# Signalling the variance of a layer norm on its own, and subtracting the mean of the statistics tile in the first norm

**Profiler page.** One profiled execution on the slowest core, in us unless ns is written; L12 is line 12 of the kernel. 1 busy time (PEld: TensorE's weight loads), 2 busy tenths in 40 slices (PEclk: granted clock), 3 DMA queues, 4 the chain that ended last, 5 costly groups with the idle time before them and its releaser, 6 DMA issues.

```text
span 549.0 us, 11692 instructions
## 1 busy us (share of the span) xinstructions
PE 530.6 (97%) x4064; PEld 505.8 (92%) x4064; DVE 491.6 (90%) x1191; ACT 418.2 (76%) x927; POOL 456.1 (83%) x574
## 2 busy tenths in 40 slices
PE   7899999999999999999999999999998999999993
PEld 7799999999999999999999999999998999999883
DVE  5998989989799898999899998998979988899877
ACT  6578797678968789596977879767896677965675
POOL 4898999979997899988999799997999878871264
PEclk9999999999999999999999999999999999999998
DMA  9823013240223301342032501324013210100004
GB/s 319 266 78 135 1 39 116 93 139 2 59 97 136 96 20 40 98 161 70 19 104 91 173 2 39 115 78 155 1 49 108 96 59 1 59 21 2 0 1 153
DMA packets 25258, 45.19 MB, mean 82 GB/s; under 512 B 3184, under 2 KB 3824, under 8 KB 25200
## 3 DMA queue, kind: packets, MB, share of 16 engines
q1 hardware_dynamic: 25056, 44.19, 24.5%
q10 hardware_dynamic: 144, 0.26, 0.1%
HBM read 36.05 MB, written 8.39 MB: 81 GB/s over the span
## 4 chain that ended last, share of the span: by engine, by line
PE 64%; DVE 26%; issue 4%; ACT 3%; POOL 3%; DMA 1%; POOLq 0%; DVEq 0%
PE pair L293 33%; PE ring L283 9%; PE ring L284 8%; PE ring L285 8%; DVE stats_ L1223 4%; DVE nod_lo L1263 3%; DVE P L1293 3%; DVE ring L1301 3%; PE ring L362 3%; DVE X L1307 2%; DVE alpha_lo L1241 2%; DVE nmean_ L1231 1%; DVE X L1254 1%; DVE powin_ L1230 1%; POOL xT_lo L981 1%
## 5 line engine op out<-in xcount | busy, mean ns | idle before, releaser
L947 POOL TENSOR_TENSOR rstd_<-powin_,minus_half 128x2 f32<-128x2 f32 (+1 forms) x124 | 104.2, 842 | 51.5 <-DVE nmean_ L1231 50.8
L668 ACT ACTIVATE X<-X,nmr_,rstd_ 128x256 f32<-128x256 f32 x190 | 102.6, 594 | 36.1 <-POOL nmr_ L964 35.9
L1223 DVE BATCH_NORM_STATS2 stats_<-X 128x6 f32<-128x512 f32 x128 | 89.7, 705 | 0.8
L585 ACT ACTIVATE fea_hi<-ring 128x512 fp32r<-128x512 f32 x96 | 55.9, 597 | 40.3 <-PE ring L285 33.1
L283 PE MATMUL ring<-adj_hi,nod_lo 128*128 128x256 f32 x256 | 74.1, 289 | 3.2 <-DVE nod_lo L1258 1.5
L283 PE MATMUL ring<-W_hi,fea_lo 128*128 128x256 f32 x256 | 71.9, 281 | 0.7 <-DVE fea_lo L1215 0.7
L1215 DVE TENSOR_TENSOR fea_lo<-ring,fea_hi 128x512 fp32r<-128x512 f32 x96 | 63.7, 681 | 9.8 <-ACT fea_hi L585 9.5
L284 PE MATMUL ring<-adj_lo,nod_hi 128*128 128x256 f32 x256 | 71.4, 279 | 0.0
L285 PE MATMUL ring<-adj_hi,nod_hi 128*128 128x256 f32 x256 | 71.4, 279 | 0.0
L285 PE MATMUL ring<-W_hi,fea_hi 128*128 128x256 f32 x256 | 71.2, 278 | 0.0
L284 PE MATMUL ring<-W_lo,fea_hi 128*128 128x256 f32 x256 | 71.2, 278 | 0.0
(11 more groups left out here) (123 smaller groups left out, 1902.7 us busy)
## 6 DMA issues: line engine op xcount, KB each, us to landing
adj_in<-adjT_dram SPq DMA_DIRECT2D x64, 256.0 KB, 3.3
xT_in<-xT_dram SPq DMA_DIRECT2D x32, 256.0 KB, 3.7
X<-x_dram SPq DMA_DIRECT2D x32, 256.0 KB, 2.7
out_dram<-X SPq DMA_DIRECT2D x32, 256.0 KB, 2.0
P<-wk_dram SPq DMA_DIRECT2D x3, 256.0 KB, 4.1
P<-w_dram SPq DMA_DIRECT2D x2, 256.0 KB, 4.8
X<-bk_dram SPq DMA_DIRECT2D x3, 128.0 KB, 4.3
P<-w_dram ACTq DMA_DIRECT2D x1, 256.0 KB, 3.7
```

What stands on the lines that cost most here:

```text
L585: return nc.scalar.activation(dst, src, ACT.Copy)
L668: half = nc.scalar.activation(nodes(target)[:, t, :], nodes(source)[:, t, :], ACT.Identity, scale=rstd[l][g][:, t:t + 1], bias=nmr[l][g][: ...
L947: tt(rstd[l][g][:, 0:n], powin[l][g][:, 0:n], minus_half[:, 0:n], ALU.pow).then_inc(rstd_ready[l], 1)
L1223: nc.vector.bn_stats(stats[l][g][:, :], by_turns(x3(g, last) if l == 3 else X[l][g])).then_inc(st_ready[l], 1)
```

**Old kernel.**

| | before |
|---|---|
| median of 3 runs | 549.9 us (549.21 to 553.1) |
| the profiled execution, own time | 550.79 us |
| its span in the profile | 549.0 us |
| TensorE busy (PE, matmuls) | 530.6 us, 97% |
| VectorE busy (DVE) | 491.6 us, 90% |
| GpSimd busy (POOL) | 456.1 us, 83% |
| ScalarE busy (ACT) | 418.2 us, 76% |
| mean granted TensorE clock | 0.996 of full speed |

**Reference program.**

```python
def _layernorm(x, axis=-1, eps=1e-05):
    m = jnp.mean(x, axis=axis, keepdims=True)
    v = jnp.var(x, axis=axis, keepdims=True)
    return (x - m) / jnp.sqrt(v + eps)

x = _layernorm(x + L0(x, adj))   # adj @ (x @ W + b) / row sums of adj
x = _layernorm(x + L1(x, adj))   # relu((adj @ x) @ W) * mask of non-zero rows
x = _layernorm(x + L2(x, adj))   # relu(D (adj + I) D x @ W + bias)
x = _layernorm(x + L3(x, adj))   # attention, three powers of the transition matrix, relu
```

**Modification.**

`powin` now increments a semaphore of its own (`var_ready`), and the powers wait for that one. `nmean` still has its semaphore for norms 1 to 3; the multiplication into `nmr` and the last norm on VectorE wait for it too. For norm 0 `nmean` is no longer computed: that norm subtracts the mean in the statistics tile in place of adding `nmean`. The order of the remaining operations is the same on every engine.

```diff
-        nmean = [narrow(f"nmean{l}_", 2) for l in range(4)]
+        nmean = {l: narrow(f"nmean{l}_", 2) for l in (1, 2, 3)}
...
-        nm_ready = [sem(f"nm{l}_ready") for l in range(4)]
+        var_ready = [sem(f"var{l}_ready") for l in range(4)]
+        nm_ready = {l: sem(f"nm{l}_ready") for l in (1, 2, 3)}
...
             def power(l, g, k):
                 n = 4 if l == 0 else 2
-                pool.wait_ge(nm_ready[l], count(g, k))
+                pool.wait_ge(var_ready[l], count(g, k))
...
             def first_power(g):
-                pool.wait_ge(nm_ready[0], g + 1)
+                pool.wait_ge(var_ready[0], g + 1)
...
             def mean_scale(l, g, k):
+                pool.wait_ge(nm_ready[l], count(g, k))
                 pool.wait_ge((rstdm_ready if l == 1 else rstd_ready[l]), count(g, k))
...
             def norm0(g, k):
...
-                    last = ts(nodes(X1[g])[:, t, :], nodes(X0[g])[:, t, :], nmean[0][g][:, t:t + 1], rstd[0][g][:, t:t + 1],
-                              ALU.add, ALU.mult)
+                    last = ts(nodes(X1[g])[:, t, :], nodes(X0[g])[:, t, :], stats[0][g][:, 3 * t + 1:3 * t + 2],
+                              rstd[0][g][:, t:t + 1], ALU.subtract, ALU.mult)
...
             def variance_eps(l, g, k, last=False):
...
-                ts(powin[l][g][:, 0:2], stats[l][g][:, 2:6:3], 1.0 / F, EPS, ALU.mult, ALU.add)
+                ts(powin[l][g][:, 0:2], stats[l][g][:, 2:6:3], 1.0 / F, EPS, ALU.mult, ALU.add).then_inc(var_ready[l], 1)
+                if l == 0:
+                    return
                 ts(nmean[l][g][:, :], stats[l][g][:, 1:6:3], -1.0, None, ALU.mult).then_inc(nm_ready[l], 1)
...
             def norm3(g, k):
+                dve.wait_ge(nm_ready[3], count(g, k))
                 dve.wait_ge(rstd_ready[3], count(g, k))
```

**Forecast.** The prediction took TensorE to bound the kernel nearly everywhere the change acts. Gains of 0.13 us in the fill and 0.06 us in the drain, about 0.2 us of 549.9, gave 549.7 us, range 548.8 to 550.7.

**After the run.** Run time went up by 6.3%.

The changed kernel takes 586.31 us (median of 6 runs, 585.06 to 587.26), against 550.86 us for the kernel before in runs beside it. The ratio is 1.063, with a 95% interval of 1.060 to 1.066: 35.5 us slower.

The account below looks back on a forecast made before the run.

Parts of the forecast that it names:

- earlier signal: Powers start after powin, not nmean: about 0.06 us gained per waiting power, of which 0.06 us each in fill and drain counts.
- 32 operations fewer on VectorE: Norm 0 without nmean: 2 us less on VectorE beside a full TensorE; perhaps 0.07 us of it counts, in the fill.
- A full TensorE hides that.: In the middle, TensorE's matmuls fill 64.75 of 65 us, so 7.6 us of added waits on GpSimd would be hidden.
- The 50.8 us of waiting for the negated mean: GpSimd's 53 waits for nmean: only 3 us would go, on an engine that isn't the bound.
- The rival for the slower side: 95 further waits on GpSimd at nmr, 0.08 us each, all on the path: 557.5 us; slower by over 1% had chance 0.02.

**Why the prediction was wrong.**

The main cause: the change turns norm 0 on GpSimd from (x + negated mean) x rstd into (x - mean) x rstd, and on GpSimd that form takes 1227 ns where the other took 560 (medians of 64 operations of 128 x 256). With the subtraction alone put into the kernel before, the time is 584.98 us, ratio 1.064; with everything of the change but the subtraction (the mean of the statistics tile is added, with the wrong sign) it is 551.39 us, ratio 1.003. So the subtraction accounts for the 35.5 us: put in alone it costs 35.4.

- **The step that failed.** The prediction's sum was an earlier signal and 32 operations fewer on VectorE, about 0.2 us in all, and it took norm 0 on GpSimd as unchanged without saying so. So the rewritten operation, of the same shape, on the same engine and as often, was priced at nothing, without a row of its new form. That operation was the whole result: 64 x 0.67 = 43 us more on GpSimd, 35.5 of which came out as time.
- **"A full TensorE hides that."** The prediction held that GpSimd isn't the bound, since TensorE's matmuls are busy for 64.75 of 65 us in the middle, and that an added cost on GpSimd would be hidden there. That told how full TensorE was, not how far the others were from holding it up. From the first norm 0 of an iteration to the end of its fourth, GpSimd was busy for 16.77 of 17.63 us, and TensorE waits for what follows norm 0. In the chain of work that ended last GpSimd's share went from 3% to 32%. With the fast norm 0 simply computed twice, the kernel took 582.59 us, 33.0 more for 37.1 us of added busy time on GpSimd. With half of the operations slow it took 14.9 us more for 23.8 us. So about 0.5 to 1.1 us in each of the eight iterations was hidden, and nearly nothing behind that.
- **The idle time of GpSimd.** The 50.8 us of waiting for the negated mean were rightly read as no prize. But they weren't a cushion for norm 0 either: only 0.4 us of that wait fell into the stretch of four norms 0 from 194 to 212 us of the kernel before; most of it lies ahead of other powers in the fixed order. With the subtraction alone put in, the wait is still 46.9 us, while ScalarE's wait for norm 0 is 31.4 in place of 2.6.
- **The earlier signal.** It was priced at about 0.06 us a power, nearly all hidden. With the signal alone, and norm 0 adding the negated mean as before, the kernel took 550.26 against 549.59 us, ratio 1.0009 (0.9992 to 1.0027). So the term is too small to be seen, as forecast, and its sign isn't shown. The VectorE operations left out brought nothing that shows either: the kernel with all but the subtraction is 0.05% to 0.49% above the kernel before.
- **The rival for the slower side.** It named the 95 further waits on GpSimd, up to 7.6 us. The kernel with those waits and the old norm 0 isn't measurably slower. A time more than 1% slower, which was given a chance of 0.02, came by another cause.

The Trainium skill, "GPSIMD Engine Reference", section 4.1, says that GpSimd is about 2x slower than VectorE for two-input operations and that "1-input is roughly line-rate". The trace agrees for two inputs: a subtraction of 128 x 512 that makes a low part takes 1300 ns on the mean on GpSimd and 681 on VectorE. For norm 0, which has one tensor input, what the Trainium skill says of one input holds for the addition at best (560 ns against 408 on VectorE); with the subtraction it is 1227 against 410 ns, 3 times as long, and there the measurement decides.

**What to carry to other kernels.**

A change of sign or of the operation is a change of cost until a row shows otherwise, above all on GpSimd: look for a row of the new form on that engine, and where there is none, give the case a price and a chance. A busy share above 99% on TensorE doesn't mean that another engine can be slowed for free; look at the stretch in which the changed operation stands, at who waits for its result, and at how full its own engine is there. Where a negated mean is cheap to have (here the 32 operations of VectorE that make it, left out, brought nothing measurable), keep the norm on GpSimd an addition.

**What the runs showed of the hardware.**

- GpSimd's operation of a tensor with two per-partition scalars, 128 x 256 in float32: add then multiply takes 554 to 562 ns at the median in every kernel that has it; subtract then multiply, and multiply then subtract, take 1222 to 1227 ns. Whether it is the subtraction, or any pair but add and multiply, wasn't tried, and why it is slower isn't shown.
- It isn't subtraction as such on that engine: of two tensors, 128 x 512, GpSimd's subtraction took 1300 ns on the mean (the low part of the adjacency) and its addition 1295 ns (the residual sum), both in the kernel before.
- VectorE shows no such difference: 408 ns with the addition, 410 ns with the subtraction (two operations of each).
- Where the scalar comes from doesn't matter: 554 ns from a column of the statistics tile, 555 ns from the tile of the negated means.
